# Attention: a computed table places the row-maxima matmuls; copies move to ScalarE and GpSimd

**Profile.** The page is one execution under the profiler, slowest core; times in us unless marked ns, Lnnn a source line. Parts: engine busy times, 40 slices in busy tenths (PEclk is TensorE's granted clock), DMA queues, the critical chain, the costliest instruction groups (busy, mean ns, idle before and its releaser), DMA issues. The chain is left out here.

```text
span 2744.4 us, 57282 instructions
## 1 busy us (share of the span) xinstructions
PE 2546.5 (93%) x19860; PEld 1674.6 (61%) x19860; DVE 2143.7 (78%) x4289; ACT 1998.8 (73%) x3723; POOL 999.5 (36%) x635
## 2 busy tenths in 40 slices
PE   6998989995999999999999999999999999999995
PEld 3332222323777777777777777777777777777773
DVE  6776777806888978888878888788887888888883
ACT  2242544583888888888888888888888888888882
POOL 1000000004544544445444454444444444544440
PEclk7686988997999999999999999999999999999997
DMA  5100000002110111001110011101111101110000
GB/s 136 37 10 10 5 10 5 1 1 83 33 31 23 33 52 33 24 23 38 48 33 23 23 38 48 33 23 31 36 42 33 31 23 38 48 32 23 23 26 21
DMA packets 57371, 86.77 MB, mean 32 GB/s; under 512 B 16553, under 2 KB 37863, under 8 KB 57191
## 3 DMA queue, kind: packets, MB, share of 16 engines
q1 hardware_dynamic: 57191, 84.46, 11.1%
HBM read 29.51 MB, written 4.19 MB: 12 GB/s over the span
## 5 line engine op out<-in xcount | busy, mean ns | idle before, releaser
L994 POOL TENSOR_TENSOR rnorm<-ssum,minus_half 128x8 f32<-128x8 f32 x384 | 664.9, 1741 | 448.3 <-DVE ssum L1039 448.3
L1344 PE MATMUL pj<-wqkv_sb,xs 128*128 128x512 f32 x1152 | 552.1, 602 | 10.8 <-ACT xs L1169 8.5
L479 ACT ACTIVATE probs<-st 128x1024 f32<-128x1024 f32 (+3 forms) x320 | 275.0, 894 | 310.0 <-PE st L557 158.3
L390 DVE TENSOR_REDUCE mpart<-sc 128x1 f32<-128x512 f32 (+3 forms) x640 | 366.2, 607 | 118.2 <-PE sc L529 58.1
L909 POOL TENSOR_TENSOR prod_s<-qk_n,tab 128x512 f32<-128x512 f32 x96 | 169.1, 1761 | 591.2 <-DVE qk_n L1046 591.2
L1361 PE MATMUL tb<-ident,prod_c 128*128 128x128 f32 x1536 | 347.3, 273 | 20.0 <-issue 17.2
L1361 PE MATMUL tb<-ident,prod_s 128*128 128x128 f32 x1536 | 346.9, 273 | 0.0
L1412 PE MATMUL ub<-ptbd,v_odd 128*128 128x128 f32 x1536 | 302.3, 278 | 37.3 <-ACT ot L1231 35.3
L1231 ACT ACTIVATE ot<-ub 64x256 f32<-64x256 f32 x768 | 289.7, 377 | 41.5 <-PE ub L1412 26.6
L1037 DVE TENSOR_REDUCE ssum<-squares 128x8 f32<-128x512 f32 x384 | 260.3, 678 | 68.1 <-ACT squares L1175 68.1
L1412 PEld LDWEIGHTS ub<-ptbd,v_odd 128*128 128x128 f32 x1536 | 241.4, 191 | 106.4 <-issue 98.8
(11 more groups left out here) (133 smaller groups left out, 4358.0 us busy)
## 6 DMA issues: line engine op xcount, KB each, us to landing
v_odd<-v_even SPq DMA_DIRECT2D x96, 384.0 KB, 3.5
v_odd<-v_even SPq DMA_DIRECT2D x96, 128.0 KB, 3.4
wqkv_sb<-in_L_ffn_Wqkv_dram SPq DMA_DIRECT2D x36, 256.0 KB, 3.1
q_rows<-q_parts SPq DMA_DIRECT2D x48, 96.0 KB
k_rows<-k_parts SPq DMA_DIRECT2D x12, 384.0 KB
wo_sb<-in_L_ffn_Wo_dram SPq DMA_DIRECT2D x6, 512.0 KB, 4.2
rot<-const_rot_dram SPq DMA_DIRECT2D x1, 2048.0 KB, 9.7
w_sb<-in_L_ffn_W_dram SPq DMA_DIRECT2D x6, 341.0 KB
```

Of the source, the lines that this page charges most:

```text
L390: v.tensor_reduce(mpart[b % 2][:, 4 * hh + ii, kc:kc + 1], sc_bank[k % 2][:, 0:width(ii, kc, chunk_of(b))], AX.X, ALU.max).then_inc(sc_fre ...
L479: a.activation(probs[n % 2][:, 2 * r:2 * r + 2, off:BANK], st_bank[r][:, :, off:BANK], ACT.Exp, scale=float(DK) ** -0.5).then_inc(exp_done ...
L994: g.tensor_tensor(rnorm[m][:], ssum[m][:], minus_half[:, 0:HC], ALU.pow).then_inc(rsqrted[m], 1)
L1344: pe.matmul(pj[m % 2][:], xs[s][:], wqkv_sb[:, m * BANK:(m + 1) * BANK], start=True, stop=True).then_inc(proj_full[m], 1)
```

**Starting point.**

- time, median of 3 runs (lowest to highest): 2729.22 us (2726.88 to 2740.0)
- the profiled execution: its time, its span: 2746.26 us, 2744.4 us
- TensorE busy: 2546.5 us (93%)
- VectorE busy: 2143.7 us (78%)
- ScalarE busy: 1998.8 us (73%)
- GpSimd busy: 999.5 us (36%)
- row-maxima reductions (VectorE, L390): 366.2 us, 640 of 607 ns
- exponentials (ScalarE, L479): 275.0 us, 320 of 894 ns

**Task.**

```python
qkv = jnp.einsum('btc,oc->bto', x, w_attn)        # x: (1, 2048, 128), layer-normalised
q, k, v = jnp.split(qkv, 3, axis=-1)              # each to (1, 16 heads, 2048, 8)
attn = jnp.einsum('bhqd,bhkd->bhqk', q, k) * DK ** (-0.5)
attn = jnp.where(mask, -jnp.inf, attn)            # mask: key later than query
attn = jax.nn.softmax(attn, axis=-1)
out = jnp.einsum('bhqk,bhkd->bhqd', attn, v)
...
out = jnp.einsum('btc,oc->bto', out, w_proj)
...
x = x + _layernorm(_L0_attn_ref(_layernorm(x, axis=-1), L0_attn_w_attn, L0_attn_w_proj), axis=-1)
x = x + _layernorm(_L0_ffn_ref(...), axis=-1)     # DEPTH = 6 layers
```

**Change tried.** A unit's place now comes from a table. The table is worked out when the kernel is built: it counts TensorE's columns from place to place, keeps a time at which VectorE should have freed each bank, and puts a unit at a place if its bank should be free one bank's columns ahead, or if the unit is due (of this block, or of the next from step 2 on). Units run ahead through all blocks in one list, up to three blocks; before, two. Only the units of block 0 and half of those of block 1 stand ahead of the loop (24, before 32), and block 1's maxima are turned in block 0. VectorE's list in the loop is now reductions alone. ScalarE copies the finished sums to `o_all` and the turned, negated maxima to a new tile `negm`; GpSimd splits them. The ring of tiles that hold the split queries and keys before their store has 6 tiles instead of 8, with a wait for the store.

```diff
...
-            NB = 2 * NCH
+            NB = 6
...
-            def share(b, place):
-
-                if b + 2 >= BLOCKS:
-                    return range(0)
-                n, places = len(units_of(b + 2)), 4 * steps_of(b)
-                return range(n * place // places, n * (place + 1) // places)
-
             def width(ii, kc, c):
                 return BANK if kc < c else P * (ii + 1)
 
             def skipped(b, j):
                 return max(0, j - 4 * chunk_of(b)) * P
+
+            ALL_UNITS = [(b, u) for b in range(BLOCKS) for u in range(len(units_of(b)))]
+            FIRST = units_before(1) + len(units_of(1)) // 2
+
+            def share_units():
+
+                now, reader, freed, k, table, block_end = 0, 0, [0] * FIRST, FIRST, {}, {}
+
+                def columns(b, u):
+                    hh, ii, kc = units_of(b)[u]
+                    return width(ii, kc, chunk_of(b)), P if kc == chunk_of(b) else 0
+
+                for b in range(BLOCKS):
+                    for j in range(steps_of(b)):
+                        cols = BANK - skipped(b, j)
+                        diag = P if j >= 4 * chunk_of(b) else 0
+                        for place in range(4):
+                            first = k
+                            while k < len(ALL_UNITS):
+                                of, u = ALL_UNITS[k]
+                                due = of <= b or (of == b + 1 and j >= 2)
+                                held = of > b + QSLOTS - 1 or (of == b + QSLOTS - 1 and b >= 1
+                                                               and now < block_end[b - 1] + 28 * BANK)
+                                if not due and (held or freed[k - 2] + BANK > now):
+                                    break
+                                w, m = columns(of, u)
+                                now = max(now, freed[k - 2]) + w + m
+                                reader = max(reader, now + P) + 5 * w // 2 + 2 * P
+                                freed.append(reader)
+                                k += 1
+                            table[b, j, place] = range(first, k)
+                            if place < 2:
+                                now += 2 * (cols + diag)
+                            elif place == 2:
+                                now += 4 * cols + 5 * P
+                    block_end[b] = now
+                return table
+
+            share = share_units()
 
             with nc.Block() as block:
                 @block.sync
...
                     def store_keys(c):
                         u = 2 * c + 1
                         sp.wait_ge(r2_made, u + 1)
                         sp.dma_start(k_parts[c, :, :, :, :].rearrange("h d a t -> (h d) a t"),
-                                     part[u][:]).then_inc(parts_stored[u], 16)
+                                     part[u % NB][:]).then_inc(parts_stored[u], 16)
...
+                    def split_max(b):
+                        s = b % 2
+                        g.wait_ge(m_copied, b + 1)
+                        if b >= 2:
+                            g.wait_ge(m_placed[s], 16 * PARTS * (b // 2))
+                        g.tensor_copy(nm[s][:, 0, :], negm[s][:]).then_inc(n1, 1)
+                        g.wait_ge(n1, b + 1)
+                        g.tensor_tensor(nrest[s][:], negm[s][:], nm[s][:, 0, :], ALU.subtract).then_inc(n2, 1)
+                        g.wait_ge(n2, b + 1)
+                        g.tensor_copy(nm[s][:, 1, :], nrest[s][:]).then_inc(n3, 1)
+                        g.wait_ge(n3, b + 1)
+                        g.tensor_tensor(nm[s][:, 2, :], nrest[s][:], nm[s][:, 1, :], ALU.subtract).then_inc(n4, 1)
+
+                    for b in range(BLOCKS):
+                        split_max(b)
+
...
-                    def split_max(b):
-                        s = b % 2
-                        mt = o_bank[s][0:QUAD * 4, 0:P]
-                        v.wait_ge(m_turned, b + 1)
-                        if b >= 2:
-                            v.wait_ge(m_placed[s], 16 * PARTS * (b // 2))
-                        v.tensor_scalar(nm[s][:, 0, :], mt, -1.0, None, ALU.mult).then_inc(n1, 1)
-                        v.wait_ge(n1, b + 1)
-                        v.scalar_tensor_tensor(out=nrest[s][:], in0=mt, scalar=-1.0, in1=nm[s][:, 0, :],
-                                               op0=ALU.mult, op1=ALU.subtract).then_inc(n2, 1)
-                        v.wait_ge(n2, b + 1)
-                        v.tensor_copy(nm[s][:, 1, :], nrest[s][:]).then_inc(n3, 1)
-                        v.wait_ge(n3, b + 1)
-                        v.tensor_tensor(nm[s][:, 2, :], nrest[s][:], nm[s][:, 1, :], ALU.subtract).then_inc(n4, 1)
-
-                    def take_out(b):
-                        c = chunk_of(b)
-                        v.wait_ge(pv_done, steps_before(b + 1))
-                        v.tensor_copy(o_all[:, b % QUADS, c * BANK:(c + 1) * BANK], o_bank[b % 2][:]).then_inc(o_free, 1)
-
-                    early = len(units_of(1)) // 2
-                    for u in range(len(units_of(0))):
-                        maxima(0, u)
-                    row_max(0)
-                    for u in range(early):
-                        maxima(1, u)
-                    split_max(0)
-                    for u in range(early, len(units_of(1))):
-                        maxima(1, u)
-                    row_max(1)
-                    split_max(1)
-                    for b in range(BLOCKS):
-                        for j in range(steps_of(b)):
-                            if j == 2 and 1 <= b and b + 1 < BLOCKS:
-                                split_max(b + 1)
-                            for place in range(4 * j, 4 * j + 4):
-                                for u in share(b, place):
-                                    maxima(b + 2, u)
-                            if j == 0 and b >= 1:
-                                take_out(b - 1)
-                        if b + 2 < BLOCKS:
-                            row_max(b + 2)
-                    take_out(BLOCKS - 1)
+                    for k, (b, u) in enumerate(ALL_UNITS):
+                        maxima(b, u)
+                        if u == len(units_of(b)) - 1:
+                            row_max(b)
...
                         for u in (2 * n, 2 * n + 1):
                             a.wait_ge(proj_full, u + 1)
+                            if u >= NB:
+                                a.wait_ge(parts_stored[u - NB], 16 * (1 if u % 2 else PARTS))
                             a.activation(part[u % NB][:, 0, :], proj[u % 2], ACT.Copy).then_inc(p1_made, 1)
                     a.wait_ge(v_ones, 1)
...
 
+                    def copy_max(b):
+                        s = b % 2
+                        a.wait_ge(m_turned, b + 1)
+                        if b >= 2:
+                            a.wait_ge(n2, b - 1)
+                        a.activation(negm[s][:], o_bank[s][0:QUAD * 4, 0:P], ACT.Copy, scale=-1.0).then_inc(m_copied, 1)
+
+                    def take_out(b):
+                        c = chunk_of(b)
+                        a.wait_ge(pv_done, steps_before(b + 1))
+                        a.activation(o_all[:, b % QUADS, c * BANK:(c + 1) * BANK], o_bank[b % 2][:],
+                                     ACT.Copy).then_inc(o_free, 1)
+
+                    copy_max(0)
                     for b in range(BLOCKS):
                         for j in range(steps_of(b)):
                             n, off = steps_before(b) + j, skipped(b, j)
                             for r in range(2):
+                                if r == 1 and j == 1 and b >= 1:
+                                    take_out(b - 1)
+                                if r == 1 and j == 2 and b + 1 < BLOCKS:
+                                    copy_max(b + 1)
                                 a.wait_ge(st_full[r], n + 1)
                                 if n >= 2:
                                     a.wait_ge(pv_done, n - 1)
...
                         for r in range(2):
                             pe.wait_ge(exp_done[r], n + 1)
                         if j == 0:
-                            pe.wait_ge(n2, b + 1)
+                            pe.wait_ge(m_copied, b + 1)
                             if b >= 2:
                                 pe.wait_ge(o_free, b - 1)
                         for hh in range(QUAD):
...
                     pe.wait_ge(o_zeroed, 2)
-                    early = len(units_of(1)) // 2
-                    for u in range(len(units_of(0))):
-                        scores_qk(0, u)
-                    for u in range(early):
-                        scores_qk(1, u)
+                    for k in range(units_before(1)):
+                        scores_qk(k)
                     turn_max(0)
-                    for u in range(early, len(units_of(1))):
-                        scores_qk(1, u)
-                    turn_max(1)
+                    for k in range(units_before(1), FIRST):
```

(40 more changed lines are left out.)

**After the run.** Change in run time: +2.6%.

The kernel after takes 2798.29 us (median; 2797.69 to 2801.79), against 2728.05 us before (median of four runs): 1.0263 times the time, with a 95% interval of 1.0211 to 1.0314. It is slower by about 70 us. All ratios come from the runs outside the chip's slower state, in which the granted clock is lower, so they are not exactly quotients of the medians.

A forecast was written before the change was run, and what follows sets the result against it. The maxima's two banks were taken to hold TensorE up, with VectorE's 322 us as floor, 118 us below today; about half, 60 us, was expected, giving 2667 us, between 2605 and 2725.

The forecast's parts named there:

- The step that failed: First attention: putting other matmuls ahead of a score whose bank should still be held; no separate size given.
- the sum: From 100 to 540 us: 75 us lost to the clock, VectorE floor 322 us, 118 us below today, about half expected.
- The floor: From 100 to 540 us: VectorE's busy time of 332 us, 322 without the copies, 118 us below today.
- half of the way down to it: First attention: about half of the 118 us down to VectorE's floor was expected as gain, 60 us.
- The stretch at the end without reductions: Last two blocks of the first attention: no maxima there, VectorE works 12.13 of 60 us, so engines are unevenly fed.
- The sum of 365 full-clock microseconds in 440: From 100 to 540 us: granted clocks 0.72 and 0.92 weigh to 365 full-clock microseconds, so 75 us are lost.
- the tie to the two banks: First attention: the maxima's two banks hold TensorE up; weight loads wait 173.6 us for reductions, reductions 58.1 us for scores.
- off the path on ScalarE: Output copies, 10.2 us, move to ScalarE, which idles 182.8 us before full-width exponentials: off the path except in the tail.
- 57 operations were said to take 60 us: Tail of the first attention: ScalarE's 57 operations take 60 us, the exception to its copies being off the path.
- The strongest way to the other side: First attention: clock near 0.72, early matmuls queue behind VectorE, maxima's longer way costs about 4 us in four blocks; 2745 us.
- The other two conditions of that forecast: In the 2745 us case: the clock stays near 0.72, and the early matmuls still queue behind VectorE.
- The smaller ring of part tiles: Ring of part tiles in the first attention: its smaller size may cost a few microseconds.

**Why the prediction was wrong.**

A faster kernel was forecast, 2667 us, and 2798.29 us was measured, 1.0263 times the time before (1.0211 to 1.0314).

**The main cause.** The table places the maxima's matmuls too late, and then all at once. (A unit is one such matmul into one of two banks, with VectorE's reduction of that bank; a step is 128 keys of a block.) The table puts three units in most full steps and needs four or more; the remainder, 2 to 30 units to a block and 238 of 640 in all, falls due at one place of step 2. TensorE's list is in order, so behind such a burst the next scores, exponentials and value matmuls all stand still, while each unit waits for one of two banks to come back from VectorE. In block 11 ScalarE idles 22.36 us so, and 182 us over all bursts. With the same units and deadlines, but the burst spread evenly over the places ahead of it, the kernel took 2746.33 us (ratio 1.0068), so the bursts cost about 52 of the 70 us; the 18 us that are left were not taken apart. With the table alone put into the kernel before it took 2787.51 us (ratio 1.0222). With everything of the change but the table, and the units again handed out evenly two blocks ahead (called the even places from here on), it took 2722.4 us (ratio 0.9975, not to be told from before).

**The step that failed:** that the table "puts other matmuls ahead of a score whose bank should still be held", and so feeds VectorE better. No run shows that this rule feeds VectorE better. Outside the burst a step of block 13 takes 2.57 us (41.1 us in 16 steps), against 3.03 us before, but these 16 steps carry 46 of the block's 64 units, so a unit came every 0.89 us there, against every 0.76 us before (48.4 us for 64); with the burst it is every 0.85 us (54.6 us for 64). The other half of the rule, that due units go in whatever the bank's state, was in the diff and not counted; the sum had no term for it. An estimate from these traces: a unit cost 0.76 us in a burst (182 / 238) and about 3.03 - 2.57 = 0.46 us as the fourth unit of a step; the difference, 0.30 us for 238 units, is 72 us. Measured were 52 us with the bursts alone gone, and 76 us between the medians of the table and of the even places, which have the longer lead too.

**The floor.** VectorE's busy time less the copies, 322 us for 440 us of the loop, was taken as a floor, and half of the way down to it as within reach (60 us off the page's 2729.22 us is 2669 us; 2667 us was stated). The sum comes out, but a floor is neared only by an engine that is never short of work. After the change VectorE's reductions waited 120.3 us for scores, against 58.1 us before: the table fed VectorE less, not more. The stretch at the end without reductions, two blocks long before the change, was named rightly as unevenness, but the table only shortened it to one block and most of another by running late.

**The clock.** The sum of 365 full-clock microseconds in 440, 75 us short, comes out, but it does not say how much time is to be had: the even places had a granted clock of 0.87 from 100 to 300 us and of 1.00 from 300 to 540 us, which is 414, and their time could not be told from before. Nor does the tie to the two banks hold as it was read, by the total for which TensorE's weight loads wait for VectorE's reductions. From 58 to 650 us that wait was 183.9 us before and 205.8 us with the even places, at the higher clock:

```profile
PEld sc L529 <- DVE mpart L390: 183.9, 339, 1.7
```

```profile
PEld sc L537 <- DVE mpart L415: 205.8, 369, 1.7
```

With the change the clock was 0.83 from 300 to 540 us (0.92 before), and 0.57 from 413 to 435 us in a burst. It was 1.00 from 300 to 540 us in both kernels without bursts. Time does go with the clock from one execution of the kernel before to another: of the 15 behind the ratio of the even places, the fastest took 2706.74 us at a mean clock of 0.974 and the slowest 2744.63 us at 0.952; which of the two sets the other is not shown. How much of the 52 us is the clock and how much the standing still of ScalarE was not separated; in these 22 us of the burst VectorE is busy 17.31 us, so a faster TensorE could have taken at most the other 4.7 us off them, but the lower level lasted until 439.9 us, so the first steps behind the burst ran at it too.

**The moves.** That the copies are off the path on ScalarE held: with them there, the split on GpSimd and no table, the time was 0.9975 times that before. (In the last 60 us ahead of 600 us, where 57 operations were said to take 60 us, ScalarE was busy 49.47 us.) That they would buy much on VectorE did not: VectorE's busy time in the loop went from 375.0 to 347.5 us with the moves alone, and no gain clear of its interval came of it.

**The strongest way to the other side** that the prediction named was the longer way of the maxima, 4 us in each of four blocks, 2745 us. TensorE does wait for the rows with the maxima, 14.0 us at four places by the view of the tile after, where none of the kernel before waits:

```profile
  PE st L586: 14.0, 4
```

But the wait comes with the table, not with the longer way. With the table alone, and the split still on VectorE, it is 14.8 us; with the longer way and even places 1.0 us:

```profile
  PE st L583: 14.8, 4
```

```profile
  PE st L560: 1.0, 2
```

And the kernel with the longer way and even places is no slower than the one before, so this is not the cause. The other two conditions of that forecast came near: the clock was 0.75 from 100 to 300 us, and early matmuls did queue behind VectorE, in the bursts; but 4 us in each of four blocks priced neither. The smaller ring of part tiles cost nothing that shows: with it and even places, and so as many units ahead of the loop as before, the first exponential starts at 58.1 us, before at 58.3 us.

**What to carry to other kernels.**

A greedy placement table with a deadline has to be counted out before it is judged: how many it places in a steady step, how many are needed, and what becomes of the rest. If the rate is below the need, the deadline turns the remainder into a burst that serialises an in-order engine and everything that stands behind it, and here an even hand-out that sometimes waits a little was better. An engine's busy sum is a floor, not a forecast, as long as the schedule that feeds it has not been looked at.

**What was not expected of the hardware.**

A stretch in which TensorE does hardly anything but fill two banks that VectorE drains ran at a granted clock of 0.57, with TensorE counted as busy 15.81 of 22 us: the upper level (1.00) as it began, the lower (0.50) from 416.0 us to its end. With the copies on ScalarE, the split on GpSimd and no table, steps with four to five and a third units evenly among the other matmuls ran at the upper level, 1.00, for 240 us at a stretch; with the same places and the copies still on VectorE the profiled execution had 0.87 and 0.78 in the two blocks with five and a third units, and why is not shown. With the moves alone ScalarE's copy of a 128x512 bank took 596 ns where VectorE's took 682 ns.
